# Moving mask sums into the score format, re-laying a hand-ordered pipeline, and folding the last norm into the last head

## Chip, cores and metric

The kernel runs on one core of a Trainium2 chip. The metric is the device time in microseconds (us) of one execution, as the median of several runs. One execution of each kernel is profiled, and all rows below come from that one.

## What is computed

A sequence of four blocks over x of shape (8, 512, 256) in float32, each followed by a residual sum and a layer norm without gain:

```python
x = layernorm(x + attention0(x))      # 16 heads of 16, causal, with biases and an inner layer norm
x = layernorm(x + x @ ternary(W).T)   # weights rounded to -s, 0, s
x = layernorm(x + attention1(x))      # 16 query / 4 key heads, normalised, rotated, window of 128
x = layernorm(x + routed(x))          # 8 heads of 128; values and outputs are gated sums over 8 experts
```

In `attention0` scores of masked positions are replaced by minus infinity ahead of a softmax. In `routed` each head has eight expert matrices for its values and eight for its outputs; a sigmoid gate keeps the best two per head, and gates out the rest with zeros.

## The kernel before

It is written in three blocks, one after another, with a barrier between them: `first_layers` (everything up to the third norm, and the gates), `routed_heads` and `last_norm`.

**`first_layers`** is a software pipeline over the eight batches. Every engine (PE for matmuls, DVE, ACT and POOL for elementwise work, SP for DMA issues) walks the same list of *places*. A batch begins a new unit of its causal attention in each of 64 places, and batches are 64 places apart, so batch b's place r falls together with batch b+1's place r-64. Constants such as `FIRST_AT`, `BACK_AT`, `FFN_AT` or `PROJ_AT` give the place of each step relative to its batch, and the program order of an engine is just: for each place, for each of its functions in the order in which `places(eng, ...)` lists them, for each batch, emit what belongs here. An engine does its instructions strictly in that order. When one waits for another engine's semaphore, everything behind it waits too.

A unit (function `maxima`) is one block of 128 queries of one head: PE multiplies queries and keys (line L999), adds the causal mask to the diagonal 128 columns by a second matmul of an identity with the mask tile (line L1000), and DVE takes the row maximum (L758). Queries and keys are in the format fp32r; the identity and the mask are bf16. Places 0 to 63 of a batch hold its units. Eight units make a pair of heads; SP loads the next pair's queries and keys four places before its first unit, after the scores of the pair three back are done. Later steps of a batch follow: `scores` and their weighted sums, at `BACK_AT` transposes back and normalisation, `OUT_AT` the projection, `FFN_AT` the ternary layer, `QKV_AT` and the windows from `WIN_AT` for the second attention, `PROJ_AT` its projection (PE, L950, read by DVE at `PROJ_READ_AT`, L904), and `X1_AT`, `X2_AT`, `X3_AT` the ends of the norms (ACT, L603, L609, L678), whose results PE transposes at `TURNS_AT` and `LATE_AT` (L945). After the last unit of batch 7 the remaining places hold only the later steps of batches 6 and 7: the tail.

The diagonal mask for the transposed scores is another thing (POOL, L489) and is not touched.

**`routed_heads`** loops over 8 heads and inside over 8 batches; all engines go through the same 64 iterations. In an iteration PE makes queries, keys, values (`values(t)`), scores and the context for this batch, and between them the expert outputs (`outputs(t)`) of the batch of the iteration before. POOL adds these into `acc` (L1358, L1363, L1369). The loop `heads` is an outer loop of four rounds with two heads in each, for two weight buffers; each head has its first batch written out and a loop over the other seven. PE reuses a ring of four PSUM banks, so each bank waits for its readers on DVE and ACT.

**`last_norm`** starts when all of that is done: per batch, DVE statistics (L1732, L1736), four small POOL operations that make the scale and shift (L1756 to L1762), four ACT operations (L1745), one store.

## Time and profile before

| | us |
|---|---|
| median of three runs | 3286.9 (3277.95, 3286.9, 3290.91) |
| the profiled execution, its own time | 3280.64 |
| its span, first to last instruction | 3278.9 |
| PE busy | 3015.6 |
| DVE busy | 2470.4 |
| ACT busy | 1579.5 |
| POOL busy | 1498.7 |

The mean granted TensorE clock was 0.955 of full speed. A busy PE is not a PE at its peak: the end of a matmul is modelled and contains time in which the next one is already streaming. So for PE the distance from one start to the next is read, not the length of a record. `PEld` is the load of a matmul's stationary operand, which can overlap the matmul ahead of it. In the timeline a row is start, length, engine, line, operation, output<-inputs, shapes, count of merged instructions, and in brackets how long the engine had been idle and what released it.

### The profile page before, as it was taken

The numbers are of one execution on the slowest core, as the hardware profiler recorded it, in microseconds if no ns is written. First come the engines' busy times: TensorE is split into PE (matmuls) and PEld (weight loads), VectorE is DVE, ScalarE is ACT, GpSimd is POOL, SyncE is SP. The second block draws the span as 40 slices with busy tenths as digits, with TensorE's granted clock in tenths as the row PEclk, the third lists the DMA queues.
The fourth block names the chain that finished last, engine by engine and source line by source line (L and its number), as shares of the span: only waits on it lengthen the run. The fifth ranks groups of instructions, "written<-read, shape, count | busy, mean of one in ns | idle before, by whom it ended". The sixth has DMA issues, their size and how long they took to land. (4 is left out here: it accounts for less than half of the span.)

```text
span 3278.9 us, 58476 instructions
## 1 busy us (share of the span) xinstructions
PE 3015.6 (92%) x15506; PEld 2295.5 (70%) x15506; DVE 2470.4 (75%) x6552; ACT 1579.5 (48%) x3806; POOL 1498.7 (46%) x2131
## 2 busy tenths in 40 slices
PE   7898888889877489999999999999999999999995
PEld 4555555555443278888888888888888888888884
DVE  4565576666554378888888888888888888888886
ACT  2456656666654234444444444444444444444444
POOL 2223333333332245555455545545555555555556
PEclk8899999999976589999999999999999999999998
DMA  4222212211100130111011010111010101011011
GB/s 120 79 72 63 83 43 74 91 48 58 44 23 23 65 135 26 38 55 39 34 59 36 28 67 26 38 55 39 26 67 26 38 26 68 26 38 58 35 38 64
DMA packets 61582, 169.71 MB, mean 52 GB/s; under 512 B 12433, under 2 KB 26129, under 8 KB 50705
## 3 DMA queue, kind: packets, MB, share of 16 engines
q1 hardware_dynamic: 61456, 168.28, 14.6%
q8 instruction: 49, 0.80, 0.1%
q14 instruction: 77, 0.62, 0.1%
HBM read 132.06 MB, written 35.65 MB: 51 GB/s over the span
## 5 line engine op out<-in xcount | busy, mean ns | idle before, releaser
L1594 PE MATMUL psB<-whl,cT 128*128 128x512 f32 x3120 | 776.9, 397 | 4.4 <-DVE vacc L1476 3.1
L1594 PE MATMUL psB<-whl,xhlB 128*128 128x512 f32 x3072 | 746.4, 392 | 0.5 <-DVE part L1472 0.3
L1594 PEld LDWEIGHTS psB<-whl,cT 128*128 128x128 f32 x3120 | 579.5, 188 | 143.0 <-DVE vacc L1476 8.0
L1594 PEld LDWEIGHTS psB<-whl,xhlB 128*128 128x128 f32 x3072 | 577.9, 188 | 128.8 <-DVE part L1472 1.8
L1404 ACT ACTIVATE weighted<-psB,go 128x256 f32<-128x256 f32 x1040 | 429.7, 470 | 380.3 <-PE psB L1594 361.0
L1358 POOL TENSOR_TENSOR total<-weighted 128x256 f32<-128x256 f32 x260 | 191.6, 737 | 856.3 <-ACT weighted L1404 822.1
L1476 DVE SCALAR_TENSOR_TENSOR vacc<-psB,gs,vacc 128x128 f32<-128x128 f32 x1536 | 435.2, 342 | 46.0 <-PE psB L1594 41.5
L758 DVE TENSOR_REDUCE nmx<-psA 128x1 f32<-128x128 f32 (+3 forms) x512 | 245.9, 485 | 289.3 <-PE psA L1000 285.4
L1358 POOL TENSOR_TENSOR total<-total,weighted 128x256 f32<-128x256 f32 x520 | 400.6, 770 | 72.9 <-ACT weighted L1404 41.4
L1414 ACT ACTIVATE vhl<-vsum 128x128 fp32r<-128x128 f32 x256 | 79.5, 311 | 467.7 <-DVE vsum L1511 467.7
L584 ACT ACTIVATE pT<-psA 128x384 f32<-128x384 f32 (+1 forms) x384 | 200.1, 522 | 164.7 <-PE psA L1022 131.9
L1476 DVE SCALAR_TENSOR_TENSOR part<-psB,go,part 128x256 f32<-128x256 f32 x520 | 225.4, 474 | 40.7 <-PE psB L1594 40.7
L999 PE MATMUL psA<-k,q 128*128 128x256 f32 (+2 forms) x512 | 224.2, 445 | 24.0 <-DMA q<-k 17.5
L1472 DVE TENSOR_SCALAR part<-psB,go 128x256 f32<-128x256 f32 x520 | 225.8, 475 | 1.0 <-PE psB L1594 0.6
L1418 ACT ACTIVATE probsB<-psB,nmaxB 128x512 f32<-128x512 f32 x256 | 176.3, 689 | 98.1 <-DVE nmaxB L1519 98.1
L1594 PE MATMUL psB<-xhlB,whl 128*128 128x512 f32 x768 | 187.7, 394 | 38.6 <-DVE whl L1460 33.8
L489 POOL TENSOR_SCALAR_AFFINE_SELECT pT<-pT 128x256 f32<-128x256 f32 x256 | 109.5, 434 | 246.1 <-ACT pT L584 245.4
L1369 POOL TENSOR_TENSOR acc<-acc,total 128x256 f32 (+1 forms) x260 | 191.9, 738 | 46.4 <-POOL total L1363 43.6
L1594 PE MATMUL psB<-khl,qhl 128*128 128x512 f32 x768 | 202.9, 399 | 0.0
L1363 POOL TENSOR_TENSOR total<-total,part 128x256 f32<-128x256 f32 x260 | 191.2, 736 | 20.6
L1673 PEld LDWEIGHTS psB<-pTB,vhl 128*128 128x128 f32 x1536 | 192.7, 188 | 5.7
L1673 PE MATMUL psB<-pTB,vhl 128*128 128x256 f32 x1536 | 194.4, 282 | 0.0
(189 smaller groups left out, 5013.4 us busy)
## 6 DMA issues: line engine op xcount, KB each, us to landing
xhlB<-routed_input SPq DMA_DIRECT2D x65, 1024.0 KB, 4.8
stage<-in_wf SPq DMA_DIRECT2D x8, 2304.0 KB, 9.9
split_heads<-raw SPq DMA_DIRECT2D x30, 512.0 KB, 2.8
q<-split_heads SPq DMA_DIRECT2D x192, 64.0 KB, 2.2
k<-split_heads SPq DMA_DIRECT2D x192, 64.0 KB, 2.3
routed_input<-xhl SPq DMA_DIRECT2D x8, 1024.0 KB, 3.9
x_in<-in_x SPq DMA_DIRECT2D x8, 512.0 KB, 3.9
x<-in_x SPq DMA_DIRECT2D x8, 512.0 KB, 4.5
```

Of the source, the lines that this page charges most:

```text
L584: a.activation(pT[:, 2 * g % SLOTS + i, to:to + width], ps[:, bank_of_score(g, s), first:first + width], ACT.Exp).then_inc(exp_ready, 1)
L758: v.tensor_reduce(out=nmx[:, g % 2, column:column + 1], in_=ps[:, MXB[count % 2], 0:(qt + 1) * P], axis=AX.X, op=ALU.max, negate=True).the ...
L999: mm(bank[:, 0:columns], q4[:, head, qt * P:(qt + 1) * P], k4[:, head, 0:columns], start=True, stop=False)
L1358: g.tensor_tensor(out=total[:], in0=weighted[:, 0, :] if k == 1 else total[:], in1=weighted[:, k, :], op=ALU.add).then_inc(added, 1)
L1363: g.tensor_tensor(out=total[:], in0=total[:], in1=part[:, t, 0, :], op=ALU.add).then_inc(added, 1)
L1369: g.tensor_tensor(out=dst, in0=dst, in1=total[:], op=ALU.add).then_inc(added, 1)
L1404: a.activation(weighted[:, k, :], ps[:, RING + c % NRING, e * D:(e + 1) * D], ACT.Copy, scale=go[:, t, 2 * pair + e:2 * pair + e + 1]).the ...
L1418: a.activation(probs[:, qt % 2, :], ps[:, PROJ + qt % 2, :], ACT.Exp, bias=nmax[:, qt:qt + 1], accum_out=rowsum[:, qt:qt + 1]).then_inc(ex ...
L1472: v.tensor_scalar(out=dst, in0=src, scalar1=scale, scalar2=None, op0=ALU.mult).then_inc(gated, 1)
L1476: v.scalar_tensor_tensor(out=dst, in0=src, scalar=scale, in1=dst, op0=ALU.mult, op1=ALU.add).then_inc(gated, 1)
L1594: last = mm(out, stationary(s), moving(m), start=(k == 0), stop=(k == n - 1))
L1673: last = mm(ps[:, CTX[half], 0:HALF], vhl[:, st, kt, :], pT[:, m, kt, half * HALF:(half + 1) * HALF], start=(k == 0), stop=(k == NT * len( ...
```

## The change

1. **Masks in the scores' format.** The identity and the mask become fp32r. The mask tile is now three blocks wide: zeros, the triangle, zeros, and the mask matmul covers 256 columns where it covered 128 (its block and the one before it; for the first block its own and the one after).
2. **The places of `first_layers` are laid anew.** Most later steps move by three to five places; some distances between a producer's and a consumer's place change; the order of the functions within a place changes on all five engines. The number of places grows by 6.
3. **The final norm goes into the last head of `routed_heads`.** The block `last_norm` disappears. In the last head, the batch that was finished an iteration or more ago is normalised and stored while the next batches run: DVE statistics in iterations 2 to 7 (after `outputs(2)`), POOL's four operations at the start and ACT's four operations after its second softmax in iterations 3 to 7, a store by SP in each of those. What is left of the last three batches follows the last outputs. For this the outer loop has three rounds, and the last two heads are written out, the last one with its first three batches written out. The three functions `norm` in the diff are POOL's, ACT's and DVE's, in this order.

```diff
-        identb = sb("identb", [P, P], BF16)
-        cmask = sb("cmask", [P, P], BF16)
+        identr = sb("identr", [P, P], F32R)
+        cmask = sb("cmask", [P, 3 * P], F32R)
...
-        FIRST_AT = (-38, -36)
-        CHUNK_AT = (-26, -20, -10, -5)
+        FIRST_AT = (-37, -36)
+        CHUNK_AT = (-26, -21, -10, -5)
...
-        WEIGH_AT, WEIGHED_AT = 31, 35
-        BACK_AT = (85, 87, 89, 91)
-        TURNS_AT = ((94, 95), (118, 121), (136, 138))
-        OUT_AT, OUT_READ_AT = (96, 97, 100, 100), (98, 98, 100, 101)
-        FFN_AT, FFN_READ_AT = (124, 124, 127, 128), (125, 125, 128, 129)
-        QKV_AT = (140, 142, 144, 146)
-        NORMS_AT = 149
-        WIN_AT, WIN_STEP = 154, 16
-        LO1_AT, T1_AT, S1_AT, AV1_AT, OT1_AT, ON1_AT = 2, (4, 6, 8), 10, (16, 20), 22, 25
-        LATE_AT = ((229, 231), (246, 248))
-        PROJ_AT, PROJ_READ_AT = (235, 235, 237, 238), (236, 236, 239, 239)
-        VAR_AT, ROOT_AT = (104, 110, 130), (108, 112, 129)
-        CENTRE_AT, ADDED_AT = 105, 107
-        VAR4_AT, ROOT4_AT = 240, 242
-        X1_AT, X2_AT, X3_AT = 114, 135, 245
-        LOGIT_AT, HI_AT = 260, 254
-        GATES_AT, GATES_STEP = 264, 2
-        LAST_AT = 329
+        WEIGH_AT, WEIGHED_AT = 30, 37
+        BACK_AT = (86, 89, 91, 93)
+        TURNS_AT = ((97, 98), (121, 124), (139, 141))
+        OUT_AT, OUT_READ_AT = (100, 101, 104, 104), (102, 102, 104, 105)
+        FFN_AT, FFN_READ_AT = (127, 127, 130, 131), (128, 128, 131, 131)
+        QKV_AT = (143, 145, 147, 149)
+        NORMS_AT = 152
+        WIN_AT, WIN_STEP = 157, 16
+        LO1_AT, T1_AT, S1_AT, AV1_AT, OT1_AT, ON1_AT = 3, (4, 6, 8), 10, (16, 20), 21, 23
+        LATE_AT = ((232, 236), (249, 251))
+        PROJ_AT, PROJ_READ_AT = (240, 240, 242, 243), (240, 240, 243, 243)
+        VAR_AT, ROOT_AT = (107, 113, 133), (110, 110, 132)
+        CENTRE_AT, ADDED_AT = 109, 111
+        VAR4_AT, ROOT4_AT = 244, 246
+        X1_AT, X2_AT, X3_AT = 117, 137, 248
+        LOGIT_AT, HI_AT = 261, 255
+        GATES_AT, GATES_STEP = 267, 2
+        LAST_AT = 335
-        CLEAR_AT, SUM_AT, TERN_AT = 20, 38, 42
+        CLEAR_AT, SUM_AT, TERN_AT = 21, 23, 36
...
-            places(sp, shifts_in, residual_in, results_out, heads_in)
+            places(sp, shifts_in, residual_in, heads_in, results_out)
-            places(pool, window, late, middle, causal)
+            places(pool, window, causal, middle, late)
-            places(act, attention, window, late, middle, project)
+            places(act, attention, window, project, late, middle)
-            places(dve, maxima, ternary, project, window, middle, late)
+            places(dve, project, maxima, window, middle, ternary, late)
-            places(pe, maxima, scores, window, late, middle, project)
+            places(pe, maxima, scores, window, project, middle, late)
...
-                    mm(bank[:, qt * P:(qt + 1) * P], identb[:], cmask[:], start=False, stop=True).then_inc(mx_ps, 1)
+                    mm(bank[:, columns - 2 * P:columns], identr[:], cmask[:, 0:2 * P] if qt else cmask[:, P:3 * P],
+                       start=False, stop=True).then_inc(mx_ps, 1)
...
-            with eng.Fori(0, FH // 2) as hh:
+            with eng.Fori(0, FH // 2 - 1) as hh:
...
+            head(0, FH - 2, (FH - 2) * B)
+            first = (FH - 1) * B
+            body(1, 0, FH - 1, 0, B - 1, first)
+            body(1, 1, FH - 1, 1, 0, first + 1)
+            body(1, 1, FH - 1, 2, 1, first + 2, **begin)
+            with eng.Fori(3, B) as b:
+                body(1, 1, FH - 1, b, b - 1, first + b, **{k: (lambda f=f, b=b: f(b)) for k, f in inside.items()})
             last_outputs(FH * B)
...
+            def norm(batch):
+                pool.wait_ge(var_ready, batch + 2)
+                pool.wait_ge(out_ready, batch + 1)
+                g.tensor_tensor(out=ve[:], in0=mv[:, :, 1], in1=eps[:], op=ALU.add).then_inc(norm_step, 1)
...
+            def last_outputs(i):
+                norm(B - 3)
+                outputs(B - 1, i, last=True)
+                norm(B - 2)
+                norm(B - 1)
...
+            def norm(batch):
+                act.wait_ge(rstd_ready, batch + 2)
+                for t in range(NT):
+                    tile = batch_of(acc, batch)[:, t, :]
+                    last = a.activation(tile, tile, ACT.Identity, bias=shift[:, t:t + 1], scale=rstd[:, t:t + 1])
+                last.then_inc(out_ready, 1)
...
+            def norm(batch):
+                dve.wait_ge(added, ((FH - 1) * B + 2 + batch + 1) * (NT * ADDS))
+                dve.wait_ge(var_ready, batch + 1)
+                for t in range(NT):
+                    last = v.bn_stats(out=stats[:, t, :], in_=batch_of(acc, batch)[:, t, :])
+                last.then_inc(stats_ready, 1)
+                dve.wait_ge(rstd_ready, batch + 1)
+                dve.wait_ge(stats_ready, batch + 1)
+                v.memset(pad[:], 0.0)
+                for t in range(NT):
+                    last = v.bn_aggr(out=mv[:, t, :], in_=stats[:, t, :])
+                last.then_inc(var_ready, 1)
...
-def last_norm(nc, dram, kept):
...
-            last_norm(nc, dram, kept)
```

## Rows read from the trace of the kernel before

**Rows 1.** Stretches: us; PE, PEld, DVE, ACT, POOL busy (instructions); clock; DMA, GB/s.

```profile
530.00:630.00 100.00, 88.00 (x534) 52.83 (x535) 68.48 (x180) 63.67 (x154) 39.30 (x68) 0.98 0.17 53
...
1030.00:1140.00 110.00, 58.10 (x194) 31.52 (x192) 36.27 (x76) 33.76 (x73) 30.49 (x43) 0.57 0.09 34
...
1190.00:3235.00 2045.00, 2040.24 (x10107) 1706.73 (x10106) 1762.03 (x4734) 912.62 (x2273) 1079.72 (x1394) 1.00 0.11 41
```

**Rows 2.** PE's waits from 330 to 830 us: total us, times, longest.

```profile
PE psA L950 <- DVE x L904: 11.3, 4, 3.1
...
PE psA L945 <- ACT x L609: 7.2, 4, 2.4
...
PE psA L1050 <- DVE o L771: 4.7, 8, 0.9
```

**Rows 3.** PE's waits from 30 to 230 us, first row.

```profile
PE psA L999 <- DMA q<-k: 13.0, 11, 2.4
```

**Rows 4.** Timeline of PE alone, from 500 to 520 us.

```profile
506.02 0.23 PE L1000 MATMUL psA<-cmask,identb 128*128 128x128 bf16 x1
506.09 1.95 PE L950 MATMUL psA<-tern,tTm 128*128 128x256 f32 x8
...
517.32 0.28 PE L1025 MATMUL psA<-q,k 128*128 128x256 f32 x1
517.53 0.43 PE L1037 MATMUL psA<-pT,vaug 128*32 128x128 f32 x8
...
518.30 0.36 PE L999 MATMUL psA<-k,q 128*128 128x256 f32 x1
518.50 0.23 PE L1000 MATMUL psA<-cmask,identb 128*128 128x128 bf16 x1
518.54 0.36 PE L1024 MATMUL psA<-q,k 128*128 128x256 f32 x1
518.74 0.28 PE L1025 MATMUL psA<-q,k 128*128 128x256 f32 x1
```

**Rows 5.** Weight loads of L999 and L1000: min/median/max ns, first and last start.

```profile
L999 PEld LDWEIGHTS psA<-k,q x512: 186/190/358, 26.9 to 865.9; 128*128 128x128 f32 x171
...
L1000 PEld LDWEIGHTS psA<-cmask,identb x512: 94/96/149, 27.1 to 866.3; 128*128 128x128 bf16 x171
```

**Rows 6.** Timeline, last iteration: a run of matmuls in one format.

```profile
3230.93 3.04 PE L1673 MATMUL psB<-pTB,vhl 128*128 128x256 f32 x24
```

**Rows 7.** Timeline from the last head's last output to the stores.

```profile
3237.56 0.73 POOL L1358 TENSOR_TENSOR total<-weighted 128x256 f32<-128x256 f32 x1 [1.29 <-ACT weighted L1404]
...
3254.84 0.72 POOL L1369 TENSOR_TENSOR acc<-acc,total 128x256 f32<-128x256 f32 x1
...
3255.91 1.41 DVE L1732 BATCH_NORM_STATS2 statsC<-acc 128x6 f32<-128x256 f32 x4 [8.88 <-PEq L1193]
3257.35 0.38 DVE L1736 BATCH_NORM_AGGREGATE mvC<-statsC 128x2 f32<-128x6 f32 x4
...
3257.82 0.23 POOL L1756 TENSOR_SCALAR veC<-mvC 128x4 f32<-128x4 f32 x1 [1.81 <-DVE mvC L1736]
...
3259.52 0.20 POOL L1762 TENSOR_TENSOR shiftC<-zeroC,shiftC 128x4 f32<-128x4 f32 x1
...
3259.76 15.83 ACT L1745 ACTIVATE acc<-acc,shiftC,rstdC 128x256 f32<-128x256 f32 x32 [9.62 <-POOL shiftC L1762]
```

**Rows 8.** Timeline of an iteration of the last head.

```profile
3145.06 0.74 POOL L1358 TENSOR_TENSOR total<-weighted 128x256 f32<-128x256 f32 x1 [3.42 <-ACT weighted L1404]
...
3156.74 0.31 ACT L1414 ACTIVATE vhl<-vsum 128x128 fp32r<-128x128 f32 x1 [2.31 <-DVE vsum L1511]
...
3164.97 1.27 DVE L1525 TENSOR_TENSOR pTB<-psB,pTB 128x512 fp32r<-128x512 f32 x2
...
3166.34 3.04 PE L1673 MATMUL psB<-pTB,vhl 128*128 128x256 f32 x24
```

**Rows 9.** Timeline at the second round of the outer loop.

```profile
1682.33 0.20 DVE L1531 COPY gs<-gates 128x64 f32 x1 [3.16 <-issue]
```

More of the change, by code:

```diff
@@ L145, in first_layers @@
         ones = x3[:, DK, 0:P]
-        tri = gw[:, 0, 0:P]
+        tri = gw[:, 0, 0:3 * P]
         ps = ctx.enter_context(nc.psum_tensor("psA", [P, 8, BANK], F32))
@@ L1305, in chunk_of, with heads, head, b_is_first @@
             return what[0] == "v", int(what[1]), c - before(what, VCH, OCH)
-        def heads(eng, body, last_outputs):
-            with eng.Fori(0, FH // 2) as hh:
-                for parity in range(2):
-                    h = hh * 2 + parity
-                    first = hh * (2 * B) + parity * B
-                    body(parity, 1 - parity, h, 0, B - 1, first)
-                    with eng.Fori(1, B) as b:
-                        body(parity, parity, h, b, b - 1, first + b)
+        def heads(eng, body, last_outputs, begin={}, inside={}):
+            def head(parity, h, first):
+                body(parity, 1 - parity, h, 0, B - 1, first)
+                with eng.Fori(1, B) as b:
+                    body(parity, parity, h, b, b - 1, first + b)
+            with eng.Fori(0, FH // 2 - 1) as hh:
+                for parity in range(2):
+                    head(parity, hh * 2 + parity, hh * (2 * B) + parity * B)
+            head(0, FH - 2, (FH - 2) * B)
[5 more added lines that the diff above has]
+                body(1, 1, FH - 1, b, b - 1, first + b, **{k: (lambda f=f, b=b: f(b)) for k, f in inside.items()})
             last_outputs(FH * B)
+        def b_is_first(b):
+            return isinstance(b, int) and b == 0
+        def batch_of(tile, batch):
+            return tile[:, batch] if isinstance(batch, int) else tile[:, bass.ds(batch, 1)].rearrange("p o t d -> p (o t) d")
         @block.sync
@@ L1369, in outputs, with iteration @@
                     g.tensor_tensor(out=dst, in0=dst, in1=total[:], op=ALU.add).then_inc(added, 1)
-            def iteration(parity, before, h, b, previous, i):
+            def iteration(parity, before, h, b, previous, i, early=None):
+                if early is not None:
+                    early()
                 pool.wait_ge(w_loaded, h * 16 + 32)
-                if isinstance(b, int):
+                if b_is_first(b):
                     outputs(previous, i)
-                cols = slice(0, SLICE) if isinstance(b, int) else bass.ds(b * SLICE, SLICE)
+                cols = slice(b * SLICE, (b + 1) * SLICE) if isinstance(b, int) else bass.ds(b * SLICE, SLICE)
                 hi = whl[1 - parity][:, 0, cols]
@@ L1381, in iteration @@
                                 op=ALU.subtract).then_inc(w_split, 1)
-                if not isinstance(b, int):
+                if not b_is_first(b):
                     outputs(previous, i)
-            heads(pool, iteration, lambda i: outputs(B - 1, i, last=True))
+            def last_outputs(i):
[3 more added lines that the diff above has]
+                norm(B - 1)
+            heads(pool, iteration, last_outputs, inside={"early": lambda b: norm(b - 3)})
         @block.scalar
@@ L1435, in iteration @@
                 exp(1)
+                if middle is not None:
+                    middle()
                 value_hi(2)
@@ L1451, in last_outputs @@
                     outputs(t, i, last=True)
-            heads(act, iteration, last_outputs)
+                    if t == 0:
+                        norm(B - 3)
+                norm(B - 2)
+                norm(B - 1)
+            heads(act, iteration, last_outputs, inside={"middle": lambda b: norm(b - 3)})
         @block.vector
@@ L1495, in _, with iteration @@
             dve.wait_ge(gates_loaded, 16)
-            def iteration(parity, before, h, b, previous, i):
+            def iteration(parity, before, h, b, previous, i, middle=None):
                 step = [0]
@@ L1559, in iteration @@
                 outputs(2, i)
+                if middle is not None:
+                    middle()
                 value_lo(3)
@@ L1575, in last_outputs @@
                     outputs(t, i, last=True)
-            heads(dve, iteration, last_outputs)
+                norm(B - 2)
+                norm(B - 1)
+            heads(dve, iteration, last_outputs, begin={"middle": lambda: norm(0)}, inside={"middle": lambda b: norm(b - 2)})
         @block.tensor
```

118 lines of the change are left out of this document (54 added, 64 removed).

## Prediction

> **What bounds the kernel now.** I read the busy time by stretches first, because the three parts of the change lie in stages with different limits. In the routed stage PE has no gap: 2040 of 2045 us, at full clock, while DVE has 1762 [rows 1]. So DVE has slack there of 283 us over about 63 iterations, 4.4 us in each, and nothing that runs on DVE, ACT or POOL costs time until it makes PE wait. In the first stage with units running, PE is busy 88 of 100 us, and no other engine more than 69 [rows 1]; here the order of four engines is what counts, so I read who makes PE wait. In the tail PE is busy 58 of 110 us at a clock of 0.57 [rows 1]: a chain of short steps of the last batches, bound by latency. The end after the last output is DVE, then POOL, then ACT in a row with PE idle [rows 7].
>
> **1. The mask in the scores' format.** Three starts show what a mask costs on PE: scores matmul at 518.30, mask 518.50, next scores 518.54, the one after 518.74 [rows 4]. So three matmuls, mask included, take 0.44 us. In one format throughout, 24 matmuls of 256 columns, each with its own weight load, take 3.04 us [rows 6]; less the last one's 0.28 [rows 4] that is 23 distances of 0.12. Three of them are 0.36, so the change gives 0.08 us per unit, although the mask then has 256 columns. Where the next matmul is not in the scores' format, it goes the other way: now the distance before the mask 0.20 and behind it 0.07 (506.02 to 506.09), together 0.27; afterwards 0.12 and the step from the scores' format to a plain float32 matmul, 0.21 (517.32 to 517.53), together 0.33 [rows 4]: 0.06 us worse. In the stretch of rows 4 there are 12 masks, 10 with a neighbour in the scores' format behind them. By that share 427 of 512 units [rows 5] gain 0.08 and 85 lose 0.06: 34 less 5 is 29 us of PE time.
>
> How much of it reaches the end? In six of eight batches PE is the nearest bound, so I take three quarters. In the first two batches units have little else between them, and PE waits for the load of the next pair's queries, 13.0 us in 200 [rows 3]; a faster mask only arrives earlier at the same load, and I take a third there. (6 x 0.75 + 2 x 0.33) / 8 is 0.65, so 19 us. The ends are 0 (all of it is waited away) and 29.
>
> The weight loads of a mask double, from 96 to 190 ns [rows 5]. I cost that at nothing, since the loads of rows 6 lie under the matmuls ahead of them; without that cover it is 512 x 0.094, 48 us. The Trainium skill (TensorE: Matmul & The Clock Gate, section on weight-path perf modes) speaks against the change here: it gives the fast weight load to 128 weights of a type that is not FP32, and the change gives that type up. The trace agrees on the load's own length (96 against 190 ns). By that rule alone the sum would lose 48 us; by rows 4 and 6 it gains 29.
>
> **2. The new places.** I look for producer-consumer distances that grow where PE waits now. A place lasts 839 us / 512 = 1.64 us on average (first to last start of a mask, [rows 5]).
> - The second half of the attention projection reuses the bank that DVE reads (`PROJ_AT` third entry). PE waits 11.3 us in four batches, 2.8 each [rows 2]. Read and reuse were one place apart (236, 237) and are now two (240, 242): up to 1.6 us per batch.
> - The transposes of x2 wait 7.2 us in four batches, 1.8 each [rows 2]. `X2_AT` to `TURNS_AT` grows from 1 to 2 places: up to 1.6.
> - The transposes back wait 0.6 us each [rows 2]; the first distance of `BACK_AT` grows from 2 to 3: 0.6.
>
> That is 3.8 us per batch, over six batches with units 23 us. PE that comes sooner often meets the next wait, so I take half, 11 us; the ends are 0 and 23. The distance X3 to its transposes and the one from tTm to `QKV_AT` stay, so those waits stay.
>
> What tightens: `PROJ_READ_AT` now equals `PROJ_AT` (240, 243), and the second half of `FFN_READ_AT` equals the place of its matmul (131). DVE then waits for PE inside a place, with the next units' maxima queued behind it, and PE waits for these two units later. I take nothing, because DVE idles about a third of the time (68 of 100 us busy, [rows 1]); the bound is one place for each of three reads, 4.9 us per batch and 39 us in all.
>
> The order of functions on SP matters only where two fall in one place: results go out at 249, 257 and 306 (57, 1 and 50 within 64), head loads at 4 modulo 8, chunk stores at 40, 45, 56 and 61; none coincide, so SP's order is as before: nothing. On the other engines it moves an instruction by less than a place: nothing, bounded by the 1.64 above. The earlier ternary sum has about 90 places until its first use at `FFN_AT`: nothing. The wider mask tile is ready long before the first queries land: nothing. In the tail the six additional places are empty for most engines and hold no time; each of three moved steps could change a wait by a place, so nothing, within 5 us either way.
>
> **3. The last norm.** Now the last sum ends at 3255.6 (3254.84 + 0.72), the last ACT operation at 3275.6 (3259.76 + 15.83) [rows 7], and the span 3.3 us later. Afterwards POOL does four small operations for the sixth batch ahead of the last outputs: 1.9 us (3257.82 to 3259.72). It has 1.3 us idle there (before 3237.56), so the last sum ends 0.6 later, 3256.2. Then POOL's seventh batch, 1.9, to 3258.1; ACT's four operations, a thirty-second part of 15.83 each, 2.0, to 3260.1. Beside these DVE does the last statistics, 1.4 and 0.4. POOL's last batch waits for ACT: 3262.0; ACT 3264.0; and the same 3.3 behind it: 3267.3 for 3278.9. That is 11.6 us less. The end could be 9 to 13, as each of the handovers may take some tenths.
>
> In the last head six iterations get DVE statistics, 1.4 + 0.4 and a small memset, some 1.9 us. They stand ahead of the second half of the low parts of the probabilities (L1525), which end at 3166.24; PE needs them halfway through the context, 3166.34 + 1.52 = 3167.86 [rows 8]. 3166.24 + 1.9 is 3168.2, so PE waits 0.4 us, six times: 2.4 us. Later in the iteration DVE's 4.4 us of slack take the rest; if they don't, it is 1.9 x 6 = 11. ACT's 2.0 us end up in an idle stretch of 2.3 (before 3156.74), POOL's 1.9 in one of 3.4 (before 3145.06) [rows 8]: nothing.
>
> The outer loop goes back twice, not three times. At such a point DVE stands for 3.2 us and PE feels part of it [rows 9]. The written-out code may cost something of its kind as well, so I take 1 us of gain, between 0 and 3.2.
>
> **Sum.** -19 - 11 - 11.6 + 2.4 - 1 = -40 us. Against the profiled execution's own 3280.6 (1.7 above its span) that is 3240.4. The median of the runs shown is 6 above the profiled one, so runs scatter by a few us; I say 3242.
>
> **Rivals.**
> - *All of it counts.* The mask's 29 us, the waits' 23, the end 11.6, the loop 1, PE never held in the last head: 65 us, 3216. For it: PE is the busiest engine where units run. Against: the load of the next pair [rows 3], which a faster PE meets more often.
> - *Only the end counts.* First-stage gains are waited away by loads and by DVE, ACT and POOL in order; -11.6 + 2.4 - 1 is -10, so 3270, or 3272 beside the runs. For it: PE has 12% of gaps already, so something else holds it too. Against: those waits are short and named [rows 2].
> - *DVE is held in the new places* (the other side). It waits for PE in the same place three times per batch: +39, with the mask's gain lost behind it and -10 at the end: +29, 3310. It decides from some 26 us up, 3.3 us per batch, at which the whole is even if the first stage gains nothing else but half of the mask. Against: DVE's idle third.
> - *The weight loads show.* A fp32r mask adds 0.094 us of load to each unit that nothing hides: +48 - 10, 3319. The skill's rule above is the one that would make it so. Against: 24 loads in 3.04 us [rows 6].
>
> **Chances.** A difference of 0.5% (16 us) is about what a measurement of this kernel tells from none; that is below 3270 or above 3303. The forecast 0.56, all of it 0.18, only the end 0.14 (3272, so within 0.5%), DVE held 0.07, loads 0.05. Faster 0.74, same 0.14, slower 0.12. The range reaches from below "all of it" (3216, less the scatter of the runs) to just above "only the end": 3208 to 3276. It leaves out the two slower cases and a little at the lower end, under 2 in 10.
>
> **What would show it.** For the mask: the start of a mask some 0.12 us behind its scores matmul of 256 columns and the next one 0.12 behind that, and the last mask clearly earlier than 866 us. For the places: PE's waits for L904 and L609 shorter per batch. If only the mask is right, the last unit comes early, but these waits stay or reappear under other names. For DVE held: new waits of DVE for PE at L904 and L817, and of PE for the row maxima. For the end: one batch of POOL and ACT work behind the last but one, about 11 us from the last sum to the end. For the last head: iterations of about 32.7 us for 32.3. The prediction is wrong if the first stage's length does not move, or if PE's gaps grow by what its matmuls save.

## The result, and the profile after

The changed kernel takes 3200.6 us (median; 3194.5 to 3201.6) beside 3284.8 for the kernel before: a ratio of 0.974 [0.9724, 0.9756], 84 us less. The direction of the forecast is right, its size is half of what came, and the time lies below the range (3208 to 3276). The profiled execution took 3200.71 us, with a span of 3199.0.

**Where the time went.** Two boundaries split the span in both traces: the start of the last mask (end of the units) and the first ACT instruction of the routed stage. That instruction is, in the timeline of ACT, before and then after:

```profile
1141.44 0.63 ACT L1392 ACTIVATE whl<-stage 128x512 fp32r<-128x512 f32 x1 [23.50 <-DMA stage<-in_wf]
```

```profile
1073.63 0.63 ACT L1467 ACTIVATE whl<-stage 128x512 fp32r<-128x512 f32 x1 [23.44 <-DMA stage<-in_wf]
```

The busy time by stretches (columns as in rows 1), first before, units and tail:

```profile
27.10:866.30 839.20, 737.39 (x4458) 448.68 (x4458) 524.98 (x1361) 499.75 (x1161) 281.83 (x527) 0.96 0.21 68
866.30:1141.40 275.10, 180.62 (x738) 99.78 (x737) 121.87 (x289) 121.97 (x283) 88.18 (x130) 0.69 0.08 29
```

The same two stretches after, and then the 100 us of units that answer to [rows 1]:

```profile
29.30:806.90 777.60, 716.13 (x4446) 488.43 (x4446) 524.96 (x1353) 492.13 (x1158) 277.66 (x526) 0.98 0.24 73
806.90:1073.60 266.70, 171.32 (x750) 97.13 (x748) 120.73 (x296) 124.54 (x286) 91.54 (x131) 0.74 0.08 30
...
530.00:630.00 100.00, 93.96 (x608) 63.41 (x607) 71.46 (x185) 68.14 (x166) 43.55 (x78) 1.00 0.26 83
```

The units lost 61.6 us (forecast: 30), the tail 8.4 (forecast: nothing), and the rest, 2137.5 to 2125.4, lost 12.1 (forecast: 10); the first mask starts 2.2 us later, so the spans are 79.9 us apart. In the units PE's idle time fell from 101.8 us (839.20 less 737.39) to 61.5, and its busy time by 21.3, beside a granted clock of 0.98 for 0.96. In the 100 us from 530 PE has 608 instructions where it had 534 [rows 1].

How far the stretches of one execution can be trusted shows in a run from below, the last norm alone, whose first stage is that of the kernel before, unchanged:

```profile
29.50:878.40 848.90, 746.15 (x4458) 454.35 (x4459) 525.43 (x1361) 500.39 (x1161) 281.71 (x527) 0.95 0.21 67
```

Its units are 9.7 us longer. PE's idle time in them is 102.8 us, as before within 1; its busy time is 8.8 us more, beside a clock of 0.95 for 0.96. The tail (878.4 to 1153.67) is 275.3 us for 275.1. So in what follows a difference of some 10 us in the length or the busy time of one execution's units says little, one in the idle time more.

PE's waits from 330 to 780 us (total us, times, longest), to set against [rows 2, 3], where the stretches are 330 to 830 and 30 to 230 us:

```profile
PE psA L1051 <- DVE o L771: 8.5, 4, 2.5
PE psA L1025 <- ACT mrow L573: 7.9, 8, 1.0
PE psA L1023 <- ACT pT L584: 5.8, 8, 1.3
...
PE psA L945 <- ACT x L678: 1.4, 4, 0.4
...
PE psA L999 <- DMA q<-k: 0.2, 1, 0.2
```

Of the three waits that the forecast sized, those for `x` at L904 and at L609 are gone; that of the transposes back for `o` grew, from 4.7 to 8.5. Behind it come the waits for the maxima's row (L573) and the transposed probabilities (L584), which were 0.3 and 1.8 us from 330 to 830 before. A wait that the forecast did not size, the second longest there, is nearly gone too: that of transposes (L945) for ACT's reads at L667, 10.7 us before and 0.3 after.

The loads and matmuls of the masks, for [rows 5] (min/median/max ns, first and last start):

```profile
L1000 PEld LDWEIGHTS psA<-cmask,identr x512: 187/190/338, 29.2 to 806.6; 128*128 128x128 f32 x171
L1000 PE MATMUL psA<-cmask,identr x512: 274/280/418, 29.3 to 806.9; 128*128 128x256 f32 x171
```

The end, from the timeline, for [rows 7]:

```profile
3186.80 0.72 POOL L1436 TENSOR_TENSOR acc<-acc,total 128x256 f32<-128x256 f32 x1
...
3187.55 1.41 DVE L1667 BATCH_NORM_STATS2 statsC<-acc 128x6 f32<-128x256 f32 x4 [5.59 <-POOL acc L1436]
...
3191.59 0.20 POOL L1411 TENSOR_TENSOR veC<-mvC,epsC 128x4 f32<-128x4 f32 x1 [2.25 <-ACT acc L1530]
...
3193.47 2.07 ACT L1530 ACTIVATE acc<-acc,shiftC,rstdC 128x256 f32<-128x256 f32 x4 [2.02 <-POOL shiftC L1417]
```

From the end of the last sum (3187.52) to the end of the span are 11.5 us, where there were 23.3 (3255.6 to 3278.9). The chain that ended last shows the routed iterations by the starts of their expert outputs, two neighbours early on and two in the last head:

```profile
1189.39 17.94 PE psB L1699 x78
1221.69 17.94 PE psB L1699 x78
...
3036.45 17.95 PE psB L1699 x78
3068.90 17.95 PE psB L1699 x78
```

An iteration takes 32.30 us, one of the last head 32.45. DVE's waits of the routed stage hold the edge of the outer loop [rows 9] twice now, 3.1 us each:

```profile
DVE gs L1619 <- issue: 6.1, 2, 3.1
```

### The profile page after: what moved, and what is told of

Read it like the earlier page. It is cut to its first block, busy times and chain, and to the rows that moved or that the text cites. A ratio compares the mean times of both kernels' runs of the same rounds, so it can differ in the third digit from the quotient of the medians.

```text
span 3199.0 us, 58024 instructions
## 1 busy us (share of the span) xinstructions
PE 2987.9 (93%) x15506; PEld 2332.3 (73%) x15506; DVE 2473.2 (77%) x6560; ACT 1575.8 (49%) x3806; POOL 1497.4 (47%) x2132
## 4 chain that ended last, share of the span: by engine, by line
PE 63%; DVE 1%; issue 1%; POOL 1%; DMA 0%; ACT 0%; DVEq 0%; SPq 0%; POOLq 0%; ACTq 0%
PE psB L1699 54%; PE psB L1778 6%; PE psB L1767 3%; DMA stage<-in_wf 0%; DVE vacc L1564 0%; POOL total L1425 0%; DVE pTB L1613 0%; DVE vhl L1603 0%; POOL total L1430 0%; ACT acc L1530 0%; DVE part L1564 0%; DVE nmaxB L1607 0%; POOL rstdC L1413 0%; POOL acc L1436 0%; DVE vacc L1560 0%
## 5 line engine op out<-in xcount | busy, mean ns | idle before, releaser
L584 ACT ACTIVATE pT<-psA 128x384 f32<-128x384 f32 (+1 forms) x384 | 197.8, 522 | 114.0 <-PE psA L1023 96.1
L999 PE MATMUL psA<-k,q 128*128 128x256 f32 (+2 forms) x512 | 220.9, 433 | 20.3 <-DMA q<-k 12.9
```

The source lines that it names most:

```text
L584: a.activation(pT[:, 2 * g % SLOTS + i, to:to + width], ps[:, bank_of_score(g, s), first:first + width], ACT.Exp).then_inc(exp_ready, 1)
L999: mm(bank[:, 0:columns], q4[:, head, qt * P:(qt + 1) * P], k4[:, head, 0:columns], start=True, stop=False)
```

## The experiments

The theory after the result: the first stage gained by its new places, and the masks gave little. The rivals: the mask's format gave what was forecast and more; one of the moved distances did nearly all of it; the rearranged order within a place did nothing. Each kernel below was timed four to ten times, beside the kernel before; "x us" is the ratio's distance from 1 times 3283, about the median of the kernel before (3278 to 3284 in these timings). The interval of a ratio is 3 to 7 us to either side, so a difference between two of them is good to about 8 us (an estimate from the intervals).

**One part at a time.** First the masks alone, on the kernel before:

```diff
-        identb = sb("identb", [P, P], BF16)
-        cmask = sb("cmask", [P, P], BF16)
+        identr = sb("identr", [P, P], F32R)
+        cmask = sb("cmask", [P, 3 * P], F32R)
...
-                    mm(bank[:, qt * P:(qt + 1) * P], identb[:], cmask[:], start=False, stop=True).then_inc(mx_ps, 1)
+                    mm(bank[:, columns - 2 * P:columns], identr[:], cmask[:, 0:2 * P] if qt else cmask[:, P:3 * P],
+                       start=False, stop=True).then_inc(mx_ps, 1)
```

> The kernel before with the fp32r masks alone; places, orders and the last norm as before. The measured change is 84 us where 40 were forecast, and by the traces 61 of it lie between the first and the last unit. If the forecast's split holds (mask 19 us of 29) the ratio is about 0.994 and the surplus is the places'. If the mask carries the surplus (a shorter unit also shortens the chain from PE to the row maximum and back), 45 us or more: ratio 0.986 or less. If the mask's PE time is waited away in the old places, under 5 us: ratio 0.998 to 1.000.

0.9983 [0.9974, 0.9993]: 6 us less, not 19. The units of the profiled execution are 840.2 us long (29.4 to 869.6) for 839.2, but one execution can't show 6 us there. What a mask costs can be read from units in both traces. (The timeline prints fp32r as f32. The scores matmuls, with `k,q` or `q,k`, are fp32r, the transposes with `ident` plain float32.) PE's timeline with the masks alone:

```profile
522.29 0.66 PE L945 MATMUL psA<-ident,split 128*128 128x128 f32 x4
522.70 0.37 PE L999 MATMUL psA<-k,q 128*128 128x256 f32 x1
522.91 0.28 PE L1000 MATMUL psA<-cmask,identr 128*128 128x256 f32 x1
523.02 0.28 PE L1025 MATMUL psA<-q,k 128*128 128x256 f32 x1
523.14 0.28 PE L1026 MATMUL psA<-q,k 128*128 128x256 f32 x1
523.26 0.60 PE L1116 MATMUL psA<-ident,oT 128*128 128x128 f32 x4
```

And what stands around [rows 4] in the kernel before:

```profile
517.89 0.65 PE L945 MATMUL psA<-ident,split 128*128 128x128 f32 x4
...
518.86 0.60 PE L1115 MATMUL psA<-ident,oT 128*128 128x128 f32 x4
```

From the scores matmul to the transposes behind the unit are 0.56 us in both (518.30 to 518.86, 522.70 to 523.26). The step of 0.20 ahead of the mask is still there, 0.21, though the mask is now in the scores' format: the scores matmul follows plain float32 transposes, and makes this step with either mask. Behind a matmul of the scores' format there is none. Such a unit before, and the same one with the masks alone:

```profile
502.94 0.28 PE L999 MATMUL psA<-k,q 128*128 128x256 f32 x1
503.06 0.23 PE L1000 MATMUL psA<-cmask,identb 128*128 128x128 bf16 x1
503.10 0.36 PE L1024 MATMUL psA<-q,k 128*128 128x256 f32 x1
503.30 0.28 PE L1025 MATMUL psA<-q,k 128*128 128x256 f32 x1
```

```profile
507.43 0.28 PE L999 MATMUL psA<-k,q 128*128 128x256 f32 x1
507.54 0.28 PE L1000 MATMUL psA<-cmask,identr 128*128 128x256 f32 x1
507.67 0.28 PE L1025 MATMUL psA<-q,k 128*128 128x256 f32 x1
507.78 0.28 PE L1026 MATMUL psA<-q,k 128*128 128x256 f32 x1
```

Here the three distances are 0.36 us with the old mask and 0.35 with the new one. So the 0.36 that the forecast expected of the new mask is what the old one already takes in such a place. Only the split differs: from the mask to the second start behind it are 0.24 us in both, as 0.04 and 0.20 with the bf16 mask and as 0.13 and 0.11 with the fp32r one. (Whether the bf16 mask is short and the step back into fp32r is paid behind it, or the start behind it is recorded early, these rows can't tell.) Where no scores matmul follows the mask, as at 506.02 in [rows 4], the whole is the same too, 2.24 us from one L999 to the next, first before and then with the masks alone:

```profile
505.44 0.74 PE L999 MATMUL psA<-k,q 128*128 128x384 f32 x1
...
507.68 0.53 PE L999 MATMUL psA<-k,q 128*128 128x384 f32 x1
```

```profile
509.92 0.74 PE L999 MATMUL psA<-k,q 128*128 128x384 f32 x1
...
512.16 0.53 PE L999 MATMUL psA<-k,q 128*128 128x384 f32 x1
```

In all three neighbourhoods the 128-column bf16 mask and the 256-column fp32r mask cost the same within 0.01 us.

The new numbers and orders of places alone (part 2 of the change, nothing else):

```diff
+        WEIGH_AT, WEIGHED_AT = 30, 37
+        BACK_AT = (86, 89, 91, 93)
...
+            places(pe, maxima, scores, window, project, middle, late)
```

> The kernel before with the new places and orders alone; masks in bf16, last norm as before. Forecast's split: 11 us, ratio 0.997. If the places carry the surplus: 40 us or more, ratio 0.988 or less. If the new places only pay with the shorter masks (they were laid for a PE that is free sooner): under 5 us, ratio about 1.0, and the sum of this and the masks alone stays well under 68 us.

0.9774 [0.9758, 0.979]: 74 us, most of the 84.

The last norm alone (part 3):

```diff
+            with eng.Fori(0, FH // 2 - 1) as hh:
...
-            last_norm(nc, dram, kept)
```

> The kernel before with the last norm inside the last head alone. Forecast: 11.6 us less at the end, 2.4 more in the last head, 1 less at the outer loop: 10 us, ratio 0.997. A rival: the written-out code and the held ring of the last head cost as much as the end gives, ratio 1.000.

0.9967 [0.9956, 0.9979]: 11 us, as forecast.

The changed kernel with the old masks (the first diff of this section backwards):

> The changed kernel with its masks in bf16 over 128 columns again. Against the changed kernel this gives the mask's worth in the new places. If the edits add up, its ratio is that of the places alone less 0.003. If mask and places need each other, taking the mask back costs more than the mask alone gave: 30 us or more, ratio 0.984 or above.

0.9735 [0.9718, 0.9753], within the interval of the changed kernel. In the new places the masks are worth nothing that can be told from none. The 6 us that they gave in the old ones are of no known source.

**What in the places.** On the kernel before, all new numbers with the old orders:

```diff
-        BACK_AT = (85, 87, 89, 91)
+        BACK_AT = (86, 89, 91, 93)
...
             places(pe, maxima, scores, window, late, middle, project)
```

> The kernel before with the new places (numbers) alone; the order of the functions inside a place, the masks and the last norm as before. The new places and orders together took 74 us. If the numbers do it all, 65 to 74 us here (ratio 0.977 to 0.980) and nothing from the orders. If the order inside a place carries a good part, 50 us or less (0.985 or above).

0.9899 [0.9883, 0.9916]: 33 us. The new orders with the old numbers:

```diff
-            places(dve, maxima, ternary, project, window, middle, late)
+            places(dve, project, maxima, window, middle, ternary, late)
...
-            places(pe, maxima, scores, window, late, middle, project)
+            places(pe, maxima, scores, window, project, middle, late)
```

> The kernel before with the new orders inside a place alone, old numbers. By the forecast an order moves an instruction by less than a place and gives nothing: ratio 0.998 to 1.002. A rival: with project ahead on DVE and ACT the bank of the first projections is free sooner in every batch, 10 us or more (0.997 or less).

0.9974 [0.9962, 0.9986]: 9 us. Together they give 74, so some 32 us (74 - 33 - 9) come only from both at once. The window's numbers alone:

```diff
-        LO1_AT, T1_AT, S1_AT, AV1_AT, OT1_AT, ON1_AT = 2, (4, 6, 8), 10, (16, 20), 22, 25
+        LO1_AT, T1_AT, S1_AT, AV1_AT, OT1_AT, ON1_AT = 3, (4, 6, 8), 10, (16, 20), 21, 23
```

> The kernel before with three numbers of the windows changed alone (LO1_AT 2 to 3, OT1_AT 22 to 21, ON1_AT 25 to 23), as in the new plan. The bank WVB is shared: the normalisation of one window (DVE reads it one place after ON1_AT) and the second score step of the next window (place 11 of that, which is 27 of this one) use it. PE waits 7.3 us in 10 cases for that read between 270 and 800 us, and it is gone with the new plan. If this sharing is part of the surplus, 8 to 20 us here (ratio 0.994 to 0.9975). If the wait only moves on, under 4 us (0.999 or above).

1.0069 [1.0052, 1.0086]: 23 us slower, where 8 to 20 us of gain were expected. The late numbers alone, as the distances of the change on the old base:

```diff
-        LATE_AT = ((229, 231), (246, 248))
-        PROJ_AT, PROJ_READ_AT = (235, 235, 237, 238), (236, 236, 239, 239)
+        LATE_AT = ((229, 233), (246, 248))
+        PROJ_AT, PROJ_READ_AT = (237, 237, 239, 240), (237, 237, 240, 240)
-        VAR4_AT, ROOT4_AT = 240, 242
+        VAR4_AT, ROOT4_AT = 241, 243
-        LOGIT_AT, HI_AT = 260, 254
+        LOGIT_AT, HI_AT = 258, 252
```

> The kernel before with the late steps alone laid as in the new plan, relative to the windows: LATE_AT second 231 to 233, PROJ_AT (237, 237, 239, 240) read at (237, 237, 240, 240), VAR4_AT 241, ROOT4_AT 243, HI_AT 252, LOGIT_AT 258. It holds the widened distance of the second projection half, the largest wait that the forecast named (2.8 us per batch, 1.6 costed), and moves the second transpose of o1 off the place where the next batch's window uses the same bank. Forecast: half of 1.6 us in six batches, 5 us (ratio 0.9985). If the late steps carry the surplus: 25 us or more (0.992 or less).

0.9951 [0.9934, 0.9968]: 16 us less. This edit takes away the wait that the forecast sized first, 11.3 us in four batches for L904 [rows 2]: it is no longer among PE's waits from 330 to 780 us. Part of it comes back under another name; from the same view,

```profile
PE psA L1037 <- DVE raw L736: 7.2, 4, 1.8
...
PE psA L945 <- ACT x L678: 5.0, 4, 1.2
```

the first is new, the second was 5.5. PE's idle time in the units fell by 9 us, from 101.8 to 92.6 (table below). The length, 840.0 us for 839.2, does not show it, as the busy time of this execution is 10 us more at a clock of 0.95 for 0.96. The tail got shorter as well: 266.2 us (867.4 to 1133.57) for 275.1.

**The same groups taken out of the new places**, one at a time, from the kernel with the places alone. The window's numbers back:

```diff
-        LO1_AT, T1_AT, S1_AT, AV1_AT, OT1_AT, ON1_AT = 3, (4, 6, 8), 10, (16, 20), 21, 23
+        LO1_AT, T1_AT, S1_AT, AV1_AT, OT1_AT, ON1_AT = 2, (4, 6, 8), 10, (16, 20), 22, 25
```

> The new places and orders (bf16 masks, old last norm; these gave 0.977) with the window's three numbers back at their old values (2, 22, 25). Alone on the old plan they cost 23 us. If they are bad by themselves, this is faster than 0.977 by 0.005 or so (0.972). If they only pay in the new plan (with the shift of the windows against the units and the new order), it is slower: 0.985 or above.

0.9851 [0.9834, 0.9867]: 25 us lost. The same edit that costs 23 us alone gives 25 among the others. The late numbers back:

```diff
-        LATE_AT = ((232, 236), (249, 251))
-        PROJ_AT, PROJ_READ_AT = (240, 240, 242, 243), (240, 240, 243, 243)
+        LATE_AT = ((232, 234), (249, 251))
+        PROJ_AT, PROJ_READ_AT = (238, 238, 240, 241), (239, 239, 242, 242)
-        VAR4_AT, ROOT4_AT = 244, 246
+        VAR4_AT, ROOT4_AT = 243, 245
-        LOGIT_AT, HI_AT = 261, 255
+        LOGIT_AT, HI_AT = 263, 257
```

> The new places and orders with the late steps back at their old distances from the windows (LATE_AT second 234, PROJ_AT 238, 238, 240, 241 read at 239, 239, 242, 242, VAR4_AT 243, ROOT4_AT 245, HI_AT 257, LOGIT_AT 263). Alone on the old plan the new distances gave 16 us. If the parts add up, this stands 16 us above the new places: 0.982. If the late steps also make room for others, 25 us or more: 0.985. If another wait had taken their place there, 5 us or less: 0.979 or below.

0.9848 [0.9831, 0.9864]: 24 lost. The middle numbers back:

```diff
-        BACK_AT = (86, 89, 91, 93)
+        BACK_AT = (88, 90, 92, 94)
-        OUT_AT, OUT_READ_AT = (100, 101, 104, 104), (102, 102, 104, 105)
-        FFN_AT, FFN_READ_AT = (127, 127, 130, 131), (128, 128, 131, 131)
+        OUT_AT, OUT_READ_AT = (99, 100, 103, 103), (101, 101, 103, 104)
+        FFN_AT, FFN_READ_AT = (127, 127, 130, 131), (128, 128, 131, 132)
-        VAR_AT, ROOT_AT = (107, 113, 133), (110, 110, 132)
-        CENTRE_AT, ADDED_AT = 109, 111
-        X1_AT, X2_AT, X3_AT = 117, 137, 248
+        VAR_AT, ROOT_AT = (107, 113, 133), (111, 115, 132)
+        CENTRE_AT, ADDED_AT = 108, 110
+        X1_AT, X2_AT, X3_AT = 117, 138, 248
```

> The new places and orders with the middle steps back at their old distances (BACK_AT 88, 90, 92, 94; OUT and its reads, CENTRE, ADDED one place earlier; ROOT_AT 111, 115; X2_AT one later; the last FFN read one later). It takes back the two other distances that the forecast named, X2 to its transposes (1.6 us a batch) and the first of BACK (0.6). By the forecast's sizes 10 to 18 us: 0.980 to 0.983. If these waits only moved, under 5 us: 0.979 or below.

0.9856 [0.9839, 0.9872]: 27 lost. The early numbers back:

```diff
-        FIRST_AT = (-37, -36)
-        CHUNK_AT = (-26, -21, -10, -5)
+        FIRST_AT = (-38, -36)
+        CHUNK_AT = (-26, -20, -10, -5)
-        WEIGH_AT, WEIGHED_AT = 30, 37
+        WEIGH_AT, WEIGHED_AT = 31, 35
-        CLEAR_AT, SUM_AT, TERN_AT = 21, 23, 36
+        CLEAR_AT, SUM_AT, TERN_AT = 20, 38, 42
```

> The new places and orders with the steps of the units' own stage back (FIRST_AT -38, CHUNK_AT second -20, WEIGH_AT 31, WEIGHED_AT 35, CLEAR, SUM and TERN at 20, 38, 42). The forecast gave these nothing: 0.976 to 0.979. A rival: WEIGHED_AT two places later lets ACT do the units' softmax first instead of standing for the weighted sum, 10 us or more: 0.980 or above.

0.9807 [0.979, 0.9823]: 11 lost. With the orders' 41 (74 less 33) the five losses add up to 25 + 24 + 27 + 11 + 41 = 128 us, for a whole of 74. (By the medians themselves, beside 3208.4 for all of the new places, the first three lose 20 to 22 us and the last 8.) So no one group did it, and the parts aren't a sum. For the window's numbers and for the orders it is shown that they are worth more when the others are in place (23 of loss and 25 of gain; 9 and 41). For the late numbers 16 and 24 can't be told apart, and the middle and the early numbers were not tried alone.

**Which order.** On top of the new numbers, one engine's new order at a time. PE's:

```diff
-            places(pe, maxima, scores, window, late, middle, project)
+            places(pe, maxima, scores, window, project, middle, late)
```

> The new places with PE's new order alone (project ahead of middle and late); the other engines in their old order, bf16 masks, old last norm. All five orders together took 41 us off the new places (0.990 to 0.977). If it is PE's order, 30 us or more of them: 0.981 or less. If the orders of the engines that read PSUM carry it, under 5 us: 0.988 to 0.991.

0.9814 [0.9798, 0.9831]: 61 us in all, 28 of the missing 41. ACT's:

```diff
-            places(act, attention, window, late, middle, project)
+            places(act, attention, window, project, late, middle)
```

> The new places with ACT's new order alone (project ahead of late and middle). In the new places BACK_AT 86 falls on the place (150 of the batch before) where ACT reads the last QKV result out of the same bank; with late and middle ahead of project or behind, ACT's read comes at another time within that place. If ACT's order carries it, 30 us or more: 0.981 or less; else 0.988 to 0.991.

0.9906 [0.9889, 0.9922]: nothing. DVE's:

```diff
-            places(dve, maxima, ternary, project, window, middle, late)
+            places(dve, project, maxima, window, middle, ternary, late)
```

> The new places with DVE's new order alone (project ahead of maxima, ternary behind middle). DVE has the most to do per place after PE, and its read of the projections frees the bank that PE's next weighted sum takes. If DVE's order carries it, 30 us or more: 0.981 or less; else 0.988 to 0.991.

0.988 [0.9863, 0.9896]: 6 us, with the intervals overlapping. POOL's:

```diff
-            places(pool, window, late, middle, causal)
+            places(pool, window, causal, middle, late)
```

> The new places with POOL's new order alone (causal ahead of middle and late). POOL stands up to 14.8 us for DVE's variances in the kernel before, and its causal selects, for which PE's weighted sums wait, were behind these in a place; now they are ahead. If POOL's order carries it, 30 us or more: 0.981 or less; else 0.988 to 0.991.

0.9902 [0.9885, 0.9918]: nothing. With the new numbers three steps of PE's `middle` or `late` share a place, modulo 64, with steps of `project`: `BACK_AT` 86 with the values of `VALUE_AT` 22, `BACK_AT` 91 with `FIRST_AT` -37, and `LATE_AT` 251 with the last chunk. With the old order, PE stands at 22 for the transposes back with the values' eight matmuls queued behind them:

```profile
420.76 0.48 PE L1022 MATMUL psA<-q,k 128*128 128x512 f32 x1
422.48 0.63 PE L1050 MATMUL psA<-ident,oTs 128*128 128x128 f32 x4 [1.24 <-ACT sq L620]
422.95 1.89 PE L950 MATMUL psA<-wv,tTq 128*128 128x256 f32 x8
```

With PE's new order the values fill that wait:

```profile
414.07 0.47 PE L1022 MATMUL psA<-q,k 128*128 128x512 f32 x1
414.38 1.89 PE L950 MATMUL psA<-wv,tTq 128*128 128x256 f32 x8
416.11 0.60 PE L1050 MATMUL psA<-ident,oTs 128*128 128x128 f32 x4
```

Is it this place alone? Old orders, new numbers, with the first transposes back moved out of the shared place:

```diff
-        BACK_AT = (86, 89, 91, 93)
+        BACK_AT = (87, 89, 91, 93)
```

> The new numbers with all old orders (0.990), but the first transpose back one place later (87 instead of 86). In the new numbers three of PE's later steps share a place with a step of project: 22 (BACK_AT 86 with the values), 27 (BACK_AT 91 with the first transposes) and 59 (LATE_AT 251 with the last projection chunk). With the old order PE's project stands behind them. At 22 it waits for ACT's read of the last QKV result, which is in the same place; the trace has 1.2 us of that per batch. If this coincidence is what PE's new order mends, 10 us or more come from this one number: 0.987 or less. If not, 0.989 to 0.991.

0.987 [0.9853, 0.9887]: about 10 us, with intervals that just overlap, of PE's 28. The wait for L620 is gone with it, which was 2.5 us in two batches between 380 and 600 us with the old orders. So by this run the place is about a third of it, though the move also changes the distance to the next transposes; where the rest of PE's 28 comes from is not shown. PE's and DVE's new orders on the new numbers:

```diff
+            places(dve, project, maxima, window, middle, ternary, late)
...
+            places(pe, maxima, scores, window, project, middle, late)
```

> The new numbers with PE's and DVE's new orders (ACT, POOL, SP old). PE's order alone took 28 us of 41 off the new numbers, DVE's 6, ACT's and POOL's none. If the two add up, 0.9795. If all 41 come from PE and DVE together, 0.977 to 0.978. If DVE's gain was the same as PE's, 0.9814.

0.9782 [0.976, 0.9804]: 72 us, all of the places' gain within the intervals. DVE's order was worth 6 without PE's and is worth 11 with it, which can't be told apart. SP's order was not tried by itself. PE's waits from 380 to 600 us, first with PE's order alone:

```profile
PE psA L1050 <- DVE o L771: 6.3, 4, 3.0
```

and with DVE's as well:

```profile
PE psA L1050 <- DVE o L771: 4.0, 2, 2.0
```

That wait falls by 2.3 us; the one for the maxima's row rises, from 2.2 to 4.2.

**One table for the units**, from the stretch between the first and the last mask of each trace, one execution each (gaps are the stretch less PE's busy time):

| places | length | PE busy | gaps | clock |
|---|---|---|---|---|
| before | 839.2 | 737.4 | 101.8 | 0.96 |
| the same first stage, in the run of the last norm alone | 848.9 | 746.2 | 102.8 | 0.95 |
| window numbers alone | 869.2 | 759.2 | 110.0 | 0.94 |
| new orders alone | 838.9 | 740.7 | 98.2 | 0.95 |
| late numbers alone | 840.0 | 747.4 | 92.6 | 0.95 |
| all new numbers | 810.9 | 722.4 | 88.5 | 0.96 |
| and PE's order | 791.5 | 720.0 | 71.5 | 0.96 |
| and DVE's order | 774.3 | 712.0 | 62.3 | 0.97 |
| all of the new places | 775.0 | 714.2 | 60.9 | 0.97 |

Gaps and busy time fall together, the orders mainly in the gaps. Of the 64 us that all of the new places take off the stretch, 41 are gaps and 23 are busy time.

## Why the prediction was half right

**What bounds the first stage** was read rightly: PE, and the order of four engines around it. The rival "all of it counts" had the right direction from the forecast, for the wrong reason: it gave the masks 29 us. The time left the range by one term, the new places; the masks' gain, which did not come, hid part of that miss by luck.

**The mask: wrong.** The step that failed is "So three matmuls, mask included, take 0.44 us". The unit it was read from follows plain float32 transposes, and the first 0.20 of the 0.44 is the scores matmul's step into fp32r, which no mask changes; behind a matmul of the scores' format the three take 0.36 already before the change. So "the change gives 0.08 us per unit" is nothing within 0.01. The "0.06 us worse" elsewhere is nothing too (2.24 us in both). Forecast 19, measured 6 alone and none in the new places.

**The weight loads: right.** They cost nothing, at 190 ns for 96: the unit's 0.56 us are the same with both, so in this run of matmuls the load lies under its neighbours. The Trainium skill (TensorE: Matmul & The Clock Gate, section on weight-path perf modes) gives the fast weight load to 128 weights whose type is not FP32; the trace agrees on the load's own length (96 and 190 ns), and by the unit's length that rule did not decide the time here.

**The places: right in kind, a seventh of the size.** Forecast 11 (0 to 23), measured 74. Four steps failed.
- "That is 3.8 us per batch": three waits were sized and all else left at its value. Two of them did go (L904, L609), the third grew (`o`, 4.7 to 8.5). Those predicted to stay fell: for `x` of X3 from 5.5 to 1.4 us in four batches, for tTm from 4.8 to 1.4. And the second longest, for L667, was not sized at all (10.7 to 0.3).
- "On the other engines it moves an instruction by less than a place: nothing, bounded by the 1.64." With the new numbers the orders are worth 41 us, those of PE and DVE together 38. An in-order engine doesn't lose the shift of one instruction but what is queued behind it: at one place eight matmuls of 1.89 us stood behind a wait of 1.24.
- "PE that comes sooner often meets the next wait, so I take half." With the late numbers alone a part of a wait does come back (7.2 us for L736). But with the other groups in place it goes the other way: the window's numbers are 23 us of loss alone and 25 of gain with the rest, the orders 9 and 41.
- A wait was priced by its idle time alone, while 23 of the 64 us are busy time. One of the four waits for L904 that the forecast sized, and the stretches around it in the kernel before:

```profile
477.70 1.10 PE L950 MATMUL psA<-wp,tTe 128*128 128x256 f32 x4 [2.73 <-DVE x L904]
```

```profile
474.00:478.00 4.00, 1.27 (x6) 0.59 (x5) 4.00 (x15) 0.69 (x1) 0.47 (x1) 1.00 0.15 34
478.00:482.00 4.00, 4.00 (x18) 1.59 (x17) 3.65 (x15) 0.60 (x1) 0.97 (x3) 0.63 0.11 44
482.00:486.00 4.00, 4.00 (x29) 2.04 (x27) 1.89 (x5) 2.05 (x4) 1.14 (x2) 0.95 0.43 157
```

The first stretch, with the gap in it, is at the full level, 2.4 GHz; behind the gap the mean is 0.63, so most of 4 us run at the lower one, 1.2 GHz. The missing clock is 0.37 of 4 us and 0.05 of the next 4, 1.7 us on top of the 2.73 (an estimate). Over the units the clock rose from 0.96 to 0.98 with the whole change, which on 737 us of busy time is some 15 us (an estimate; the clock is shown to two digits, and the same first stage had 0.95 and 0.96). No run changes the clock and leaves the waits, so the clock's share is argued, not shown.

**DVE held in the new places** did not come as a loss. From 330 to 780 us DVE waits for PE at L904 once, 1.1 us, and at L817 4.5 us where it was 8.4; of the signs named, only PE's wait for the maxima's row rose, from 0.3 to 7.9 us. PE's wait for what DVE reads at L904 is gone, and DVE's order, with `project` first, is worth 6 to 11 us.

**The tail:** forecast zero within 5, measured 8. It comes with the places: with these alone the tail is 262.0 us (802.0 to 1063.96) for 275.1, and with the late numbers alone 266.2.

**The last norm: right.** The forecast had 11.1 us from the last sum to the end, and the trace shows 11.5; the outer loop's edge falls away once; an iteration of the last head is 32.45 for a predicted 32.7, so the 2.4 us of loss were too many (0.15 in each of six is 0.9). Alone it is 11 us, for 10.

**Open.** Why the window's numbers cost 23 us alone. By the table they add 8 us of gaps, and 13 to 22 of busy time at a clock of 0.94. PE stands ahead of the transposes of `split` there, for nothing that the profile shows; from 380 to 600 us it is

```profile
PE psA L945 <- issue: 5.1, 4, 2.2
```

and neither the kernel before nor the one with all of the new places has such a wait. `LO1_AT` 3 leaves one place instead of two to the first of `T1_AT`, 4, which would do that, but this is argued and was not tried by itself; nor is it shown which of the other groups makes up for it. The source of the masks' 6 us in the old places is open too.

## To carry to other kernels

In a pipeline of in-order engines a schedule is worth what its parts do together: a group of distances that loses alone can be needed in the whole, so sizing waits one by one gives neither the size nor always the sign. List which steps fall into the same place after the shift, and for each ask how much work is queued behind the one that can wait; that is one spot where an order within a place pays (here about a third of the gain of PE's order). Price a matmul by the distance over several of its neighbours, in both formats, and both behind a neighbour of the same format and behind one of another. Where single executions are compared, read the idle time beside the length: the same code took 839.2 and 848.9 us, with 101.8 and 102.8 us of gaps.

## What the hardware showed

- An fp32r matmul of 256 columns behind one of another format stands 0.20 to 0.21 us ahead of the next start: behind plain float32 (518.30 to 518.50, 522.70 to 522.91) and behind the bf16 mask (518.54 to 518.74). Behind fp32r it is 0.11 to 0.13 (502.94 to 503.06, 507.54 to 507.67, 507.67 to 507.78).
- The start behind a bf16 mask of 128 columns is recorded 0.04 us after the mask's [rows 4] and the next one 0.20 later. The sum, 0.24, is that of an fp32r mask of 256 columns and its successor; a single distance does not give the price.
- A gap of 2.73 us on PE was followed by 4 us at a mean granted clock of 0.63, mostly the lower of its two levels.
- A go-back of the outer loop leaves DVE standing 3.1 us (two such waits after the change, three before); between the heads written out there is none.
